# Cross attention in chunks of keys: a loop of eight units a turn, the column maxima spread one chunk later, and the query products moved

## The edit

The loop that all engines run over the units takes eight units in a turn instead of four, and three turns instead of seven; six units more stand behind it, written out. On TensorE the spread of `cmax` moves from the end of chunk 0 to chunk 1, between that chunk's scores and the row-sum product. The transposes of the normalised x move from chunk 4 to chunk 5, behind the attention product, and ScalarE takes them at chunk 6. The second of the two qk products of a half moves from chunk 9 to chunk 10, and is taken at chunk 11 instead of 10.

```diff
@@ over_slots
-            with eng.Fori(0, NU // 4 - 1) as i:
-                for u0 in range(2, 6):
+            with eng.Fori(0, NU // 8 - 1) as i:
+                for u0 in range(2, 10):
                     for c in range(NC):
-                        slot(i, u0, c)
-            for u0 in range(NU - 2, NU + 2):
+                        slot(i * 2, u0, c)
+            for u0 in range(NU - 6, NU + 2):
                 for c in range(NC):
                     slot(0, u0, c)
@@ ScalarE
-                if next_q(u0) and c == 5:
+                if next_q(u0) and c == 6:
                     take_xT(i + (u0 + 2) // 4)
...
-                if next_qk(u0) and c in (8, 10):
-                    take_qk(i + (u0 + 1) // 4, qk_half(u0), c // 2 - 4, (ps_x, ps_y))
+                if next_qk(u0) and c in (8, 11):
+                    take_qk(i + (u0 + 1) // 4, qk_half(u0), c // 11, (ps_x, ps_y))
@@ TensorE
+                if weighed(u0) and c == 1:
+                    pe.wait_ge(cmax_ready, i * 4 + u0)
+                    for j in range(4):
+                        last = pe.transpose(ps_c[:, P * j:P * j + P], cmax[:, j:j + 1].to_broadcast([P, P]), ident[:])
+                    last.then_inc(cmax_ps, 1)
                 if finished(u0) and c == 1:
                     pe.wait_ge(acc_done, i * 48 + (12 * (u0 - 2) + 12))
...
                     weigh(u0 - 2, NC - 1)
-                if weighed(u0) and c == 0:
-                    pe.wait_ge(cmax_ready, i * 4 + u0)
-                    for j in range(4):
-                        last = pe.transpose(ps_c[:, P * j:P * j + P], cmax[:, j:j + 1].to_broadcast([P, P]), ident[:])
-                    last.then_inc(cmax_ps, 1)
                 if weighed(u0) and c >= LAG:
                     weigh(u0 - 1, c - LAG)
-                if next_q(u0) and c == 4:
-                    pe.wait_ge(rinv_ready, i * 4 + (u0 - 1))
-                    transpose_x(i + (u0 + 2) // 4)
                 if finished(u0) and c == 5:
...
                     last.then_inc(att_ps, 1)
+                if next_q(u0) and c == 5:
+                    pe.wait_ge(rinv_ready, i * 4 + (u0 - 1))
+                    transpose_x(i + (u0 + 2) // 4)
...
-                if next_qk(u0) and c in (7, 9):
+                if next_qk(u0) and c in (7, 10):
                     k = u0 // 4 + u0 % 4 // 3
-                    if c == 9:
+                    if c == 10:
                         pe.wait_ge(qk_ready, i * 8 + (8 * k + 4 * qk_half(u0) + 2))
...
-                    make_qk(qk_half(u0), c // 2 - 3, (ps_x, ps_y))
+                    make_qk(qk_half(u0), c // 10, (ps_x, ps_y))
```

## The computation

```python
def _L0_xattn_ref(x, context, Wq, Wk, Wv, Wo):
    q = (x @ Wq).reshape(B, L, H, DH).transpose(0, 2, 1, 3)
    k = (context @ Wk).reshape(B, R, H, DH).transpose(0, 2, 1, 3)
    v = (context @ Wv).reshape(B, R, H, DH).transpose(0, 2, 1, 3)
    scores = jnp.einsum('bhld,bhrd->bhlr', q, k) * SCALE
    attn = jax.nn.softmax(scores, axis=-1)
    out = jnp.einsum('bhlr,bhrd->bhld', attn, v)
    return out.transpose(0, 2, 1, 3).reshape(B, L, INNER) @ Wo

x = x + _L0_xattn_ref(_layernorm(x, axis=-1), ctx_1024, Wq, Wk, Wv, Wo)
```

## The kernel as it stood

| what | value |
|---|---|
| time, median of 3 runs | 1707.35 us (1706.93 to 1707.8) |
| the profiled execution: its own time | 1708.84 us |
| its span in the trace | 1707.0 us |
| TensorE (PE) busy | 1638.3 us, 96% |
| VectorE (DVE) busy | 1202.1 us, 70% |
| ScalarE (ACT) busy | 987.8 us, 58% |
| GpSimd (POOL) busy | 964.8 us, 57% |
| granted TensorE clock, mean | 0.989 |

### Its profile

How to read it: one execution, slowest core, us unless ns; L and a number is a source line. 1 busy time by engine, 2 the same in 40 slices (tenths; PEclk the granted TensorE clock), 3 DMA queues, 4 the chain that set the end, 5 groups by cost and what they waited for, 6 DMA issues and landing times. The chain is left out here.

```text
span 1707.0 us, 27726 instructions
## 1 busy us (share of the span) xinstructions
PE 1638.3 (96%) x8912; PEld 1295.4 (76%) x8912; DVE 1202.1 (70%) x1747; ACT 987.8 (58%) x1671; POOL 964.8 (57%) x622
## 2 busy tenths in 40 slices
PE   5899999999999999999999999999999987999999
PEld 4677777777777777777777787778777764788888
DVE  3767776777677767776777677767777885956555
ACT  3656665666566656666666566656666661444332
POOL 2557565756575656565756575656565763842120
PEclk9999999999999999999999999999999998989999
DMA  5202020202020201010111011111111002001110
GB/s 183 78 10 69 10 69 12 69 10 69 12 64 15 68 9 50 31 56 16 47 32 48 32 47 32 47 34 47 32 47 32 19 1 80 1 19 38 55 37 25
DMA packets 59362, 70.49 MB, mean 41 GB/s; under 512 B 3632, under 2 KB 58304, under 8 KB 59200
## 3 DMA queue, kind: packets, MB, share of 16 engines
q1 hardware_dynamic: 59200, 68.49, 12.8%
HBM read 67.43 MB, written 1.05 MB: 40 GB/s over the span
## 5 line engine op out<-in xcount | busy, mean ns | idle before, releaser
L269 POOL TENSOR_TENSOR pT_lo<-pex,pT_hi 128x512 fp32r<-128x512 f32 (+1 forms) x416 | 592.6, 1435 | 211.6 <-ACT pT_hi L335 210.1
L329 ACT ACTIVATE sT<-ps_s 128x512 f32<-128x512 f32 (+1 forms) x416 | 248.0, 596 | 473.9 <-DVE smax L466 382.4
L553 PE MATMUL ps_s<-qk_hi,ctxT_hi 128*128 128x512 f32 (+1 forms) x832 | 341.4, 410 | 15.7 <-issue 8.8
L466 DVE TENSOR_TENSOR smax<-ps_s,smax 128x512 f32<-128x512 f32 (+1 forms) x352 | 241.5, 686 | 162.4 <-PE ps_s L553 161.8
L435 DVE TENSOR_TENSOR acc<-acc,pex 128x512 f32<-128x512 f32 (+1 forms) x352 | 347.7, 988 | 0.0
L567 PE MATMUL ps_o<-pT_hi,ctx_hi 128*128 128x512 f32 (+1 forms) x832 | 334.2, 402 | 4.6 <-POOL pT_lo L269 3.5
L567 PE MATMUL ps_o<-pT_lo,ctx_hi 128*128 128x512 f32 (+1 forms) x832 | 329.9, 396 | 0.0
L553 PE MATMUL ps_s<-qk_lo,ctxT_hi 128*128 128x512 f32 (+1 forms) x832 | 329.7, 396 | 0.0
L553 PE MATMUL ps_s<-qk_hi,ctxT_lo 128*128 128x512 f32 (+1 forms) x832 | 328.6, 395 | 0.0
L567 PE MATMUL ps_o<-pT_hi,ctx_lo 128*128 128x512 f32 (+1 forms) x832 | 327.7, 394 | 0.0
L455 DVE TENSOR_TENSOR pex<-sT,ps_m 128x512 f32<-128x512 f32 (+1 forms) x416 | 277.6, 674 | 16.3 <-PE ps_m L592 15.9
(11 more groups left out here) (160 smaller groups left out, 1898.5 us busy)
## 6 DMA issues: line engine op xcount, KB each, us to landing
ctx_raw<-in_ctx_dram SPq DMA_DIRECT2D x64, 384.0 KB, 3.8
ctxT_raw<-in_ctxT_dram SPq DMA_DIRECT2D x48, 384.0 KB, 4.0
w_raw<-in_experts_dram SPq DMA_DIRECT2D x10, 768.0 KB, 4.7
ctxT_raw<-in_ctxT_dram SPq DMA_DIRECT2D x16, 449.0 KB, 3.5
ctx_raw<-in_ctx_dram SPq DMA_DIRECT2D x16, 65.0 KB
wq<-in_Wq_dram SPq DMA_DIRECT2D x1, 1024.0 KB, 5.3
wkT<-in_WkT_dram SPq DMA_DIRECT2D x1, 1024.0 KB, 7.8
wv<-in_Wv_dram SPq DMA_DIRECT2D x1, 1024.0 KB, 7.3
```

The lines of the kernel that those rows point to most:

```text
L269: pool.tensor_tensor(pT_lo[0:w, m0 % NH_, :], pex[0:w, m0 % NP_, :], pT_hi[0:w, m0 % NH_, :].bitcast(F32), ALU.subtract).then_inc(lo_done, 1)
L329: act.activation(sT[0:w, c, :], ps_s[0:w, BANK[c], :], ACT.Copy).then_inc(s_ready, 1)
L466: dve.tensor_tensor(smax[0:w, :], ps_s[0:w, BANK[c], :], before, ALU.max).then_inc(max_done, 1)
L553: last = pe.matmul(ps_s[0:w, BANK[c], :], a[:, t, keys(c)], b[:, u0 % 2, t, u0 // 2 % 2, :], start=t == 0 and k == 0, stop=t == KT - 1 and ...
```

## Expected

TensorE, busy 96% of the span, was taken to bound the changed stage. Terms -5.9 - 6.5 - 3 + 20, with zero for qk, gave +5 us: 1712 us, range 1695 to 1722; slower 0.52.

## On the chip

The kernel now needs 0.69% more time.

| what | before | changed |
|---|---|---|
| time, median of 7 runs each | 1706.93 us (1703.34 to 1708.77) | 1719.05 us (1714.18 to 1722.85) |
| ratio to before, 95% interval | | 1.0069 [1.0054, 1.0085] |
| the profiled execution: its own time | 1708.84 us | 1717.9 us |
| its span in the trace | 1707.0 us | 1716.1 us |
| from the first to the last scores in the trace | 1352.1 us | 1359.8 us |

The kernel became slower by 0.7%, 12 us between the medians and 9 us between the two profiled executions.

A forecast was written before the change was run, and what follows sets the result against it.

The forecast's parts named there:

- The main cause: Even units, product needing pT_lo: with the spread about 1.4 us later, TensorE waits about 1.35 us in 15 units, 20 us.
- The reason for the small slack: Even units: the chain from the spread includes the split of ctxT, leaving no slack; odd units lack it and have room.
- The loop: Back edge of the loop over units: four of six stalls go, 1.47 us each, 5.9 us less together.
- The transposes of x one chunk later: Transposes behind the attention product, where the reciprocal has long ended: TensorE's wait for it goes, 6.5 us less.
- the saved change of matmul kind: Spread next to the row-sum product on TensorE: saves a change between matmul kinds, estimated 0.1 us in 31 units, 3 us.
- the qk products: Second qk product's wait (6.7 us in 15 waits) only moves to before the next unit's first scores; counted zero.
- the strongest counter-argument: Helper engines catch up before pT_lo, as the ctxT split runs ahead; only gains stay: 1692 us; faster was given 0.28.

## Review

### Why the prediction was right, and which of its terms were off

The prediction said slower, with 1712 us in a range to 1722; 1719.05 us was measured, 1716.07 us in a second comparison.

- **The main cause stands as it was forecast.** Moving the spread of the column maxima behind the next chunk's scores makes TensorE wait in each even unit for the first low part of the weights (`pT_lo`), because the chain from the spread to it runs through VectorE, ScalarE and GpSimd and had little slack. Forecast 20 us in 15 units; measured 21.0 us in the chunk of the product that needs it. With the spread alone put back the kernel took 1697.35 us, 21.7 us less than the changed one, and its wait for `pT_lo` fell from 19.9 to 3.5 us.
- **The reason for the small slack was named rightly too.** In even units both ScalarE and GpSimd do a split of `ctxT` (0.94 and 2.14 us) between the spread and the first `pT_lo`. With the later spread kept, and this split three chunks later, the loss in that chunk vanished and the kernel took 1700.88 us. Odd units, which have no such split there, lost nothing in that chunk, as was said.
- **That 20 came so near to 21 is partly luck.** The prediction took half of a pair of `pT_lo` (3.01/2) for the first one and found no slack. The first took 1.30 us and ended at 620.30, 0.37 us ahead of the product at 620.67; over the 15 even units this slack was 0.36 to 0.64 us in the kernel before. By that alone the loss would have been smaller, as in the unit that was read: it lost 0.97 us. But in 12 of the 15 units the first `pT_lo` of the changed kernel took 1.72 to 1.78 us, each time with VectorE at its first addition of the row sums when it started (in one unit the addition started at 709.11 and `pT_lo` at 709.14); in the other three units, the one that was read among them, the addition started later and `pT_lo` took 1.28 us. The 12 units lost 1.4 to 1.7 us, and the mean of all 15 is 1.40 us, where 1.35 was forecast. This longer `pT_lo` stood nowhere in the prediction.
- **The loop.** Four of six stalls at the back edge were to go, 5.9 us; 6.8 us went at the chunk ahead of a back edge, 6.3 of them at the four that are gone. The stall is 1.2 to 1.7 us a turn in the traces of the two kernels.
- **The transposes of x one chunk later** were to give 6.5 us, the wait for the reciprocal; they gave 8.3 us in the two chunks where they stood and stand. Most of the rest is in how a wait is counted. The wait of 0.94 us in each of seven units runs from the end of the matmul ahead, but matmuls in a row start 0.23 us apart while each lasts 0.39 to 0.40, so the start comes later by more than the wait: 625.95 behind 624.62 is 1.33 us instead of 0.23, 1.10 us in each unit and 7.7 us in all.
- **Wrong: the saved change of matmul kind (3 us).** The spread next to the row-sum product saves nothing worth the name. The chunks 0 and 1, where both stand, cost 0.9 us more than before with the spread late, and 1.0 us more with the spread put back and all else kept, so the place is worth 0.1 us. In the timeline the row sum starts 0.54 us after the spread (616.28 to 616.82). Before, the scores started 0.36 us after the spread (612.50 to 612.86) and the row sum 0.32 us after the last scores (614.11 to 614.43): what the place saves at the scores, it pays ahead of the sum. The estimate was not worked out from such starts.
- **Wrong: the qk products (zero).** It was right that the wait for their taking moves, from the second product to the next unit's first scores. But it grew on the way: with the products at their old chunks the stage took 4.0 us less (1359.8 to 1355.8 us), and 4.4 us less with the spread back too. The waits alone show less, 9.2 us before (6.7 and 2.5) against 11.1 (0.4 and 10.7); the starts show the cost. Before, the second product began 0.79 us after the matmul ahead of it (685.33 to 686.12), against 0.33 us in the changed kernel, where it doesn't wait: 0.46 us. Now the scores begin 0.95 us after the matmul ahead (697.18 to 698.13) instead of 0.23, and the next one 0.33 us behind them (698.46) instead of 0.23: 0.82 us. The difference is 0.36 us; against the kernel with the products at their old chunks 12 units lose that much, within 0.04 us, and two lose 0.2 us.
- **The sum.** Forecast -5.9 - 6.5 - 3 + 0 + 20 = +5 us. Measured, in units 2 to 30: -6.8 - 8.3 - 0.1 + 4.2 + 21.0 = +10.0 us, where the stretches between the scores give +9.9; the first two units give 2.3 us back, in both traces of the changed kernel, for a reason that stays open. Two terms were forecast too favourably, by 3 and 4 us; of the other three, the loop and the transposes gave 2.7 us more than forecast and the spread cost 1.0 us more. The measured times, 8 to 12 us above the kernel before, also hold the part behind the last scores, which took 332.6 and 328.8 us in two executions of the changed kernel.
- **What the strongest counter-argument missed.** It let VectorE, ScalarE and GpSimd catch up before the first `pT_lo`, for 1692 us. They can't: the chain starts with the spread, ScalarE has its split of `ctxT` behind the chain's own `pT_hi` (618.94, then 619.48), and GpSimd sat idle 5.99 us ahead of its split, waiting for that.

### What to carry to other kernels

Before a small step of the bounding engine is moved later, follow the chain that it starts through the other engines to where the bounding engine needs its end, and compare it with the work that is left in between: here the chain stayed 4.1 to 4.4 us long up to the split while TensorE's work after the spread shrank by six matmuls, and a busy share of 57% on GpSimd said nothing of it. Ask also what a delayed instruction will run beside at its new time: beside an addition on VectorE the first `pT_lo` took 1.72 to 1.78 us instead of 1.30. A wait that is moved to another place isn't saved until the new place has been timed: price both ends, and by the distance between starts, as a wait counted from the end of an overlapped matmul is too short. Changes that came in one packet are worth separating; here the later spread cost 16 to 22 us and the longer loop with the later transposes of x gave 15 to 17 us in the stage, and the kernel with only these two took 1690.85 us against 1707.81 us.

### What the runs showed of the hardware

VectorE's first addition of the row sums (0.68 us at its shortest) and GpSimd's first `pT_lo` of an even unit (1.29 to 1.30 us in the kernel before) lengthened each other in the changed kernel. In 12 units the addition was running when `pT_lo` started, and `pT_lo` took 1.72 to 1.78 us. In the other three, as here, `pT_lo` started first, and the addition took 1.5 us:

```profile
622.61 1.28 POOL L269 TENSOR_TENSOR pT_lo<-pex,pT_hi 128x512 fp32r<-128x512 f32 x1
```

```profile
622.91 1.52 DVE L435 TENSOR_TENSOR acc<-pex 128x512 f32<-128x512 f32 x1
```

So the one that started second took 0.4 to 0.8 us longer. No run here moved only one of the two, so the conflict is read from these times and was not tried by itself.

The part behind the last scores has the same instructions in all kernels here, and takes 326.8 to 332.6 us; in two executions of the changed kernel it took 332.6 and 328.8 us. These two, in stretches (us, length; busy time and instructions of PE, of TensorE's weight loads, of DVE, ACT and POOL; the granted clock of TensorE, share of the DMA engines, GB/s); first the one with 332.6 us:

```profile
1383.50:1403.50 20.00, 18.55 (x109) 13.40 (x108) 16.42 (x25) 13.42 (x23) 12.77 (x9) 1.00 0.00 1
1403.50:1423.50 20.00, 15.33 (x81) 10.01 (x80) 13.66 (x27) 8.41 (x13) 10.36 (x7) 0.91 0.00 0
1423.50:1443.50 20.00, 13.03 (x31) 7.79 (x32) 11.29 (x19) 0.89 (x2) 10.13 (x10) 0.67 0.60 166
1443.50:1463.50 20.00, 19.22 (x114) 10.39 (x113) 14.02 (x14) 6.89 (x8) 10.43 (x8) 0.99 0.02 5
```

and the other, with 328.8 us:

```profile
1403.10:1423.10 20.00, 15.30 (x82) 10.04 (x81) 13.67 (x27) 8.43 (x14) 10.37 (x7) 0.91 0.00 0
1423.10:1443.10 20.00, 13.02 (x37) 7.47 (x38) 11.29 (x19) 1.58 (x3) 9.97 (x10) 0.74 0.62 169
1443.10:1463.10 20.00, 19.21 (x148) 11.30 (x148) 15.57 (x17) 8.82 (x12) 12.36 (x9) 1.00 0.01 2
```

Where TensorE is busy 13.0 of 20 us the granted clock is 0.67 in one and 0.74 in the other, between the two levels of 1.2 and 2.4 GHz, and in the 20 us behind it the first gets through 114 matmuls and the second through 148. The Trainium skill ("TensorE: Matmul & The Clock Gate", Part 1) says that a gate passes the full or half clock by how busy TensorE has lately been; the trace agrees, with 1.00 where TensorE is busy 18.55 of 20 us and 0.67 where it is busy 13.03. Over the eight traces the length goes with this clock: 331.6 to 332.6 us in the three where the second and third 20 us behind the last scores have 0.91 and 0.67, 328.8 to 329.4 us in the three with 0.91 and 0.74 or 1.00 and 0.66, and 326.8 and 327.1 us in the two with 1.00 and 0.74. That the clock alone makes the difference was not shown: other causes in that part were not separated. For a change in another stage it means that a few us of the total are not its doing, and that the stage is better timed between two marks of its own.
